# Attention strips on one ring of seven PSUM banks, value products for two quarters at once

### What is the reference?

```python
allowed = (adj > 0) | (jnp.swapaxes(adj, 1, 2) > 0) | eye
qkv = x @ Wqkv.T + bqkv                         # 8 heads of 16
scores = jnp.einsum('bhqd,bhkd->bhqk', q * scale, k)
scores = jnp.where(allowed[:, None], scores, -jnp.inf)
attn = jax.nn.softmax(scores, axis=-1)
ctx = jnp.einsum('bhqk,bhkd->bhqd', attn, v)
```

### What does the change do?

All strips, preparations and turned maxima take turns on one ring of seven banks. Query strips run six slots ahead of the key strips instead of eight. The maxima are turned in the third slot of the unit before instead of its first. Value products are taken for two quarters in every second slot, at the slot's end. The mask's last step is done in two halves, in the first and the fourth slot. The queue of transfers stores rows and the turned mask ahead of the shift row, and the high parts of the queries and keys before the low ones. GpSimd makes the second graph's rows before it begins on the experts' weights, and each later graph's one earlier; two clears move from VectorE to GpSimd, and a third is cut to half.

```diff
-WAYS = 3
+WAYS = 3
+BANKS = 7
+AHEAD_BY = 6
+def scored_at(it, kt):
+    u, group = divmod(NT * it + kt + AHEAD_BY, NT)
+    return (u, group) if 0 <= u < UNITS else None
+def turned_at(it, kt):
+    return it + 1 if kt == 2 and 0 <= it + 1 < UNITS else None
 def rotation():
...
+            scored = scored_at(it, kt)
+            for even in range(0, GH, 2):
+                for hh in (even, even + 1) if it >= 0 else ():
+                    at["keys", it, kt * GH + hh] = n % BANKS
+                    n += 1
+                for hh in (even, even + 1) if scored else ():
+                    at["scores", scored[0], scored[1] * GH + hh] = n % BANKS
+                    n += 1
+            if kt > 0 and prepares:
+                at["work", it, kt] = n % BANKS
+                n += 1
+            if turned_at(it, kt) is not None:
+                at["max", turned_at(it, kt)] = n % BANKS
+                n += 1
...
-        s1 = [pb(f"s1_{k}", [P, N], F32) for k in range(3)]
-        s2 = [pb(f"s2_{k}", [P, N], F32) for k in range(GH)]
+        ps = [pb(f"ps{k}", [P, N], F32) for k in range(BANKS)]
...
                 for it in range(FIRST, UNITS):                     # the queue of transfers
                     if 0 <= it + 3 < UNITS:
                         load_unit(it + 3)
-                    if 0 <= it + 1 < UNITS:
-                        shift(it + 1)
                     if it >= 1:
                         store_ctx(it - 1)
                     if first_of(it) is not None:
                         store_rows(first_of(it))
+                    if 0 <= it + 1 < UNITS:
+                        shift(it + 1)
                     if second_of(it) is not None:
                         store_parts(second_of(it))
...
                 norm(0)                                            # GpSimd
+                norm(1)
+                for k in range(2, AHEAD):
+                    nc.gpsimd.memset(ks[k][:].bitcast(F32), 1.0).then_inc(late_ones, 1)
                 load_pack(0)
...
                 for b in range(B):
-                    if b > 0:
-                        norm(b)
                     if b >= 2:
                         mask(b)
+                    if b >= 1 and b + 1 < B:
+                        norm(b + 1)
...
                 def by_key(u, kt, hh):                             # TensorE
-                    if m >= GH:
-                        pe.wait_ge(exp_done, m - 3)
-                    nc.tensor.matmul(s2[hh][:], strip(ks[k], hh, SCORE + 1, slice(kt * P, (kt + 1) * P)), strip(qs[k], hh, SCORE + 1, slice(0, N)), start=True, stop=False)
+                    at = bank["keys", u, m]
+                    nc.tensor.matmul(take(at)[:], strip(ks[k], hh, SCORE + 1, slice(kt * P, (kt + 1) * P)), strip(qs[k], hh, SCORE + 1, slice(0, N)), start=True, stop=False)
+                    free[at] = (exp_done, TILES * u + m + 1)
...
-                            if even == 0 and NT * it + kt >= 2:
-                                values(*divmod(NT * it + kt - 2, NT))
-                        if kt == 0:
-                            if 0 <= it + 1 < UNITS:
-                                maxima_turned(it + 1, bank["work", it, 0])
-                        elif first_of(it) is not None:
+                        if kt > 0 and first_of(it) is not None:
                             b, at = first_of(it), bank["work", it, kt]
                             adj_turned(b, kt - 1, at) if kt < 3 else x_turned(b, at)
-                        elif second_of(it) is not None:
+                        if kt > 0 and second_of(it) is not None:
                             b, at = second_of(it), bank["work", it, kt]
                             project(b, kt - 1, at) if kt < 3 else project_v(b, at)
+                        if turned_at(it, kt) is not None:
+                            maxima_turned(turned_at(it, kt), bank["max", turned_at(it, kt)])
+                        if kt in (0, 2) and NT * it + kt >= 2:
+                            values(*divmod(NT * it + kt - 2, NT))
+                            values(*divmod(NT * it + kt - 1, NT))
```

More of the change, by code:

```diff
@@ L200, in rotation @@
     for it in range(FIRST, UNITS):
+        prepares = first_of(it) is not None or second_of(it) is not None
         for kt in range(NT):
-            if 0 <= it + 2 < UNITS:
-                for hh in range(GH):
-                    at["scores", it + 2, kt * GH + hh] = n % 3
+            scored = scored_at(it, kt)
+            for even in range(0, GH, 2):
+                for hh in (even, even + 1) if it >= 0 else ():
+                    at["keys", it, kt * GH + hh] = n % BANKS
                     n += 1
-            prepares = first_of(it) is not None or second_of(it) is not None
-            if 0 <= it + 1 < UNITS if kt == 0 else prepares:
-                at["work", it, kt] = n % 3
+                for hh in (even, even + 1) if scored else ():
[3 more added lines that the diff above has]
+                at["work", it, kt] = n % BANKS
                 n += 1
-    at["kind"] = n % 3
+            if turned_at(it, kt) is not None:
+                at["max", turned_at(it, kt)] = n % BANKS
+                n += 1
+    at["kind"] = n % BANKS
     return at
@@ L309, in store_parts @@
                     for side, order in enumerate(((0, 0, 1), (0, 1, 0))):
+                        sp.wait_ge(hi_ready, 2 * b + side + 1)
+                        for n in range(3):
+                            if order[n] == 0:
+                                sp.dma_start(qk_d[b, side, n].rearrange("d h n -> (d h) n"), parts[:, b % 2, side, 0].bitcast(F32)).then_inc(parts_out[b % 2], 16)
                         sp.wait_ge(parts_ready, 2 * b + side + 1)
-                        for n, part in enumerate(order):
-                            sp.dma_start(qk_d[b, side, n].rearrange("d h n -> (d h) n"), parts[:, b % 2, side, part].bitcast(F32)).then_inc(parts_out[b % 2], 16)
+                        sp.dma_start(qk_d[b, side, order.index(1)].rearrange("d h n -> (d h) n"), parts[:, b % 2, side, 1].bitcast(F32)).then_inc(parts_out[b % 2], 16)
                 def load_unit(u):
@@ L463, in exps @@
                         act.wait_ge(pv_done, NT * (u - 1) + kt + 1)
-                    nc.scalar.activation(pt[:, m], s2[hh][:], ACT.Exp).then_inc(exp_done, 1)
+                    nc.scalar.activation(pt[:, m], ps[bank["keys", u, m]][:], ACT.Exp).then_inc(exp_done, 1)
                 def result(u):
@@ L475, in negated, with turned_adj @@
                         act.wait_ge(shift_in[(u - 2) % AHEAD], 32 * ((u - 2) // AHEAD + 1))
-                    nc.scalar.activation(nmx[:, u % 2], ps[0:TILES, 0:P], ACT.Copy, scale=-1.0).then_inc(nmx_ready, 1)
-                def turned_adj(b, g, ps):
+                    nc.scalar.activation(nmx[:, u % 2], ps[bank["max", u]][0:TILES, 0:P], ACT.Copy, scale=-1.0).then_inc(nmx_ready, 1)
+                def turned_adj(b, g, at):
                     act.wait_ge(adjT_ps, 2 * b + g + 1)
@@ L494, in turned_x, with high @@
                         act.wait_ge(v_ps, b - 1)
-                    nc.scalar.copy(xT[:, b % 2], ps[:]).then_inc(xT_sb, 1)
-                def high(b, side, ps):
+                    nc.scalar.copy(xT[:, b % 2], ps[at][:]).then_inc(xT_sb, 1)
+                def high(b, side, at):
                     act.wait_ge(qk_ps, 2 * b + side + 1)
@@ L500, in high @@
                         act.wait_ge(parts_out[b % 2], 96 * (b // 2))
-                    nc.scalar.activation(parts[:, b % 2, side, 0], ps[:], ACT.Identity, bias=bias[:, side:side + 1], scale=1.0).then_inc(hi_ready, 1)
+                    nc.scalar.activation(parts[:, b % 2, side, 0], ps[at][:], ACT.Identity, bias=bias[:, side:side + 1], scale=1.0).then_inc(hi_ready, 1)
                 act.wait_ge(weights_in, 48)
@@ L516, in _ @@
                         if it >= 0:
-                            exps(it, kt, 2)
-                            exps(it, kt, 3)
-                        if kt == 0:
-                            if 0 <= it + 1 < UNITS:
-                                negated(it + 1, s1[bank["work", it, 0]])
-                        elif first_of(it) is not None:
-                            b, ps = first_of(it), s1[bank["work", it, kt]]
-                            if kt < 3:
-                                turned_adj(b, kt - 1, ps)
-                            else:
-                                turned_x(b, ps)
-                        elif second_of(it) is not None:
[L529 to L533, removed]
+                            for hh in range(GH):
+                                exps(it, kt, hh)
+                        if first_of(it) is not None:
+                            b = first_of(it)
+                            if kt in (1, 2):
+                                turned_adj(b, kt - 1, bank["work", it, kt])
+                            if kt == 3:
+                                turned_x(b, bank["work", it, kt])
+                        if second_of(it) is not None:
```

(71 more changed lines are left out.)

47 lines of the change are left out of this document (20 added, 27 removed).

### What does the profiler show before the change?

One profiled execution on the slowest core, in us unless ns is written; L12 is line 12 of the kernel. 1 busy time (PEld: TensorE's weight loads), 2 busy tenths in 40 slices (PEclk: granted clock), 3 DMA queues, 4 the chain that ended last, 5 costly groups with the idle time before them and its releaser, 6 DMA issues. The chain is left out here.

```text
span 1942.7 us, 30592 instructions
## 1 busy us (share of the span) xinstructions
PE 1404.0 (72%) x7617; PEld 813.0 (42%) x7629; DVE 1242.7 (64%) x4490; ACT 977.1 (50%) x1829; POOL 1044.1 (54%) x1007
## 2 busy tenths in 40 slices
PE   3899999999996677767417777246666519999940
PEld 1343434434332344434215555123443317777730
DVE  5777777777770377777626766357566517777747
ACT  2376777777663344434206555234344207777730
POOL 5767567676501336565634777513464634666640
PEclk7699999999997788877759999766566659999975
DMA  7666667766623133221135655254251245666639
GB/s 214 203 191 191 192 202 232 219 210 199 180 67 110 46 95 99 89 77 44 60 110 186 203 188 190 87 163 121 92 169 39 78 176 187 231 228 231 232 103 294
DMA packets 214191, 302.41 MB, mean 156 GB/s; under 512 B 23984, under 2 KB 132528, under 8 KB 209072
## 3 DMA queue, kind: packets, MB, share of 16 engines
q1 hardware_dynamic: 190000, 244.55, 41.0%
q0 software_dynamic: 24064, 56.47, 8.7%
HBM read 186.52 MB, written 114.15 MB: 155 GB/s over the span
## 5 line engine op out<-in xcount | busy, mean ns | idle before, releaser
L1488 POOL DMA_INDIRECT y_d<-e_ys,e_goal x312 | 330.8, 1060 | 207.0 <-DVE e_ys L1556 123.2
L549 DVE CUSTOM_DVE_ANT_0 a_junk<-a_s,a_nm 128x512 bf16<-128x512 f32 x512 | 333.8, 686 | 145.0 <-PE a_s L653 144.5
L464 ACT ACTIVATE a_pt<-a_s 128x512 f32<-128x512 f32 x512 | 277.1, 596 | 158.4 <-PE a_s L674 157.8
L1540 DVE TENSOR_TENSOR e_h_low<-e_h_full,e_h_high 128x512 fp32r<-128x512 f32 x234 | 162.4, 694 | 72.8 <-ACT e_h_full L1596 72.8
L1595 ACT ACTIVATE e_h_high<-e_ps_h,e_pack 128x512 fp32r<-128x512 f32 x234 | 163.2, 698 | 85.1 <-PE e_ps_h L1632 85.1
L653 PE MATMUL a_s<-a_ks,a_qs 48*128 48x512 f32 x512 | 191.7, 580 | 9.1 <-DVE a_parts L568 3.1
L828 POOL DMA_INDIRECT xs_d<-f_xo,f_rslot_i x128 | 123.4, 964 | 81.5 <-DVE f_rslot_i L932 41.5
L1596 ACT ACTIVATE e_h_full<-e_ps_h,e_pack 128x512 f32<-128x512 f32 x234 | 163.8, 700 | 0.0
L828 POOL DMA_INDIRECT xs_d<-g_xo,g_rslot_i x128 | 123.7, 966 | 48.6 <-issue 44.9
L684 PE MATMUL a_ps_c<-a_pt,a_va 128*32 128x512 f32 x1024 | 136.5, 605 | 0.0
L674 PE MATMUL a_s<-a_nm,a_eye_less 64*128 64x512 bf16 x512 | 131.1, 391 | 0.9
(11 more groups left out here) (305 smaller groups left out, 3210.3 us busy)
## 6 DMA issues: line engine op xcount, KB each, us to landing
e_pack<-split_d SPq DMA_DIRECT2D x39, 1026.5 KB, 5.5
qk_d<-a_parts SPq DMA_DIRECT2D x96, 256.0 KB, 3.0
e_xs<-xs_d SPq DMA_DIRECT2D x78, 260.0 KB, 4.5
e_pack<-split_d SPq DMA_DIRECT2D x39, 513.5 KB, 3.8
a_adj_i<-adj SPq DMA_DIRECT2D x16, 1024.0 KB, 9.3
a_qs<-qk_d SPq DMA_DIRECT2D x64, 192.0 KB, 4.1
a_ks<-qk_d SPq DMA_DIRECT2D x64, 192.0 KB, 5.0
adjT_d<-a_adjT SPq DMA_DIRECT2D x16, 512.0 KB, 8.2
```

The source lines that it names most:

```text
L464: nc.scalar.activation(pt[:, m], s2[hh][:], ACT.Exp).then_inc(exp_done, 1)
L549: nc.vector.tensor_tensor_reduce(out=junk[:, n % 4], in0=s1[bank["scores", u, j]][:], in1=mask_of(u // GROUPS)[:, qt], scale=1.0, scalar=- ...
L1488: g.indirect_dma_start(y_d, bass.IndirectOffsetOnAxis(goal[:, h, t:t + 1], 0), ys[:, h, t], None).then_inc(y_out[h], 16)
L1540: v.tensor_tensor(h_low[:, h, f], h_full[:, h, f], h_high[:, h, f].bitcast(F32), ALU.subtract).then_inc(low_sb, 1)
```

### How fast was the old version?

| | before |
|---|---|
| median time | 1942.18 us |
| the profiled execution: its time, its span | 1944.47 us, 1942.7 us |
| TensorE busy from 250 to 350 us | 99.64 of 100 us, granted clock 1.00 |
| VectorE, ScalarE, GpSimd busy, same stretch | 75.29, 71.24, 69.06 us |
| TensorE busy from 50 to 100 us | 43.00 of 50 us, granted clock 0.64 |
| TensorE busy from 600 to 640 us | 17.32 of 40 us |

### Faster or slower?

New time over old: 1.0141, so slower.

The changed kernel takes 1966.30 us (median of 4 runs, 1965.89 to 1974.89) against 1940.55 us beside it (median of 4, a fourth run being added to the three of the table before): 1.0141 times the time before, 95% interval 1.0100 to 1.0181. It is slower, above the range that was given.

The account below looks back on a forecast made before the run. TensorE was taken to bound the attention stage, about 600 us, its busy time including waits for banks. Gains of 10, 10 and 15 us less 16 us lost gave about 20 us less: 1922 us, range 1885 to 1952 us.

Parts of the forecast that it names:

- the joined values: Attention stage: taking two quarters of value products together drops 64 switches from strips to values, about 10 us gained.
- the late shift row: Negated maxima turned at the third slot, transfer queued behind mask's store and adjacency load: 1 us stall in 16 units, 16 us lost.
- the startup: Start of attention: GpSimd doing both norms before weight splitting removes most of VectorE's 11.88 us idle, about 10 us gained.
- the ring: Shared banks in attention: query strips get more room behind VectorE, 0.1 us a slot, about 15 us gained in all.
- the sum: Whole kernel: gains and losses added as 10 + 10 + 15 - 16, about 20 us less, so 1922 us.
- The strongest way to the other side: Shift row always lands behind the mask's store, 4 us late in 16 units; without ring gain about 1985 us; no separate chance.
- a new wait of some 0.3 us: Second query strip of a pair waits for a previous key strip's exponential, some 0.3 us, replacing much of the old wait.

### Why was the prediction wrong?

The changed kernel is slower by 1.4% because TensorE meets two new waits, and mending one gives little back while the other stands. One is for the shift row, which the change queues behind the stores and loads of rows. The other is for a projection's bank, which VectorE leaves full behind a maximum that it can't begin; before the change, a quarter of the values between the pairs covered that. With VectorE draining first and nothing else the kernel took 1958 us, with the shift row turned a slot earlier and queued first 1952 us, with both 1915 us, against 1966 us as changed: 8 and 14 us alone (the 8 not clear of noise), 51 us together.

**Wrong: the joined values and the late shift row, priced apart at 10 us gained and 16 us lost.** This is the step that failed. Together they were to cost 6 us, and they cost 59. With only these two taken back (a quarter of the values between the pairs of each slot, and the shift row turned a slot earlier and queued first, the query strips seven slots ahead) the kernel took 1908 us, a ratio of 0.9836 against 1.0141 as changed. The rest of the change is thus worth some 30 us, where the startup and the ring had been put at 25.

**The joined values.** Two quarters at once were to save about 10 us by fewer switches from strips to values. That priced the switches and not what the values did where they stood. With the shift row early and VectorE's emptying of the bank (its drain) left late, joining cost 45 us (1952 against 1908 us), and the waits for the projection's bank, 38.8 us in the changed kernel, were gone with the values put back. The term for this wait, 0.88 + 1.09 + 0.79 us per graph, was not in the sum at all. With the drain mended too, joining still cost 11 to 14 us (1915 against 1901 us, ratios 0.9893 and 0.9835). Only where the shift row stayed late did it not lose: with the values put back and nothing else the kernel took 1976 us against 1966, since the shift row's waits rose from 19.1 to 57.5 us. That this is near the 10 us forecast is chance; the switches are the same in all three comparisons, and in the other two the sign is the opposite.

**Right in mechanism, far too small: the late shift row, 1 us in each of 16 units, 16 us.** Its waits were 19.1 us in the changed kernel (11.3 of them at the start), and mending it alone gave 14 us, so the size looks right. But the bank's waits held TensorE back there. With VectorE draining first, the shift row's waits came to 40.8 us, one of them, of 3.85 us, was followed by 7 us at a granted clock of 0.56, and its lateness is worth some 40 us (1958 against 1915 us when only its place in the queue is mended). With the values between the pairs it is worth 68 us (1976 against 1908). The strongest way to the other side that was named, the shift row behind the mask's store, had the mechanism: with the drain mended, moving that store alone behind the shift row gave 25 us (1958 to 1934), and moving the rows' other stores and loads too gave 19 more (1915).

**Right in direction: the ring.** It was put at 15 us, a gain that a new wait of some 0.3 us for the key strips' exponentials would mostly take back. Undone it cost 25 us in the changed kernel and 21 us in the repaired one, with both waits mended. The new wait is there and was 0.40 us in a pair of 1.05 us, in place of 0.43 us for a maximum in a pair of 1.11 us before the change. Why the gain is larger than forecast was not followed.

**Right as far as seen: the startup.** About 10 us were forecast from GpSimd making the second graph's rows sooner; the first exponential came 8.6 us earlier, although 11.3 us of waiting for the first shift row stood in the way, which the forecast had not seen. This part of the change was not run by itself.

**Wrong in kind: the sum.** The terms were added as if each wait were paid by itself. Here they are not: with VectorE draining first, 38.8 us of waits for the bank went and the shift row's rose from 19.1 to 40.8 us, so that 8 us were won. The likely reason, which the waits fit but no run shows apart, is that while TensorE stands for the one, the other's transfer goes on.

### What carries over to other kernels?

Before work is moved out of a gap between two matmul groups, look at what other engines finish in that gap: the values between the pairs were no filler, they were the time in which a bank was emptied. Where an engine works in a fixed order, a short drain that frees a shared buffer belongs ahead of an operation whose input isn't there yet. And a small transfer that the next stage needs goes ahead of large ones that nothing needs soon; a wait that is hidden behind another shows its size only when the other is gone, so mend both before judging either.

### What was unexpected of the hardware?

A wait of TensorE was paid for twice: behind 3.85 us without matmuls, with VectorE draining first and the shift row late, 7 us ran at a granted clock of 0.56, most of them at 1.2 GHz, and sixteen value matmuls took 3.17 us instead of 1.92; behind waits of about 1 us in the changed kernel (at 301.97 and 321.59 us of its trace) the strips kept their 0.5 us. And a transfer of 4 KB held up TensorE by up to 8.1 us in the steady stretch (from 150 to 520 us of the same run), when stores and loads of rows, 1 MB among them, were queued ahead of it.
